# Joining the row sums of neighbouring edge tiles by a one-row addition on VectorE, and the dot products of three layers on VectorE

### Which function is being tuned?

```python
es, ev = h_s[edge_src], h_v[edge_src]
m_s1 = w1 * es * e0
m_s2 = w4 * einsum('eci,ei->ec', ev, e1) * _inv(3)        # the dots
m_v1 = (w2 * es)[:, :, None] * e1[:, None, :]
m_v2 = w3[:, :, None] * ev * e0[:, :, None]
m_v3 = w5[:, :, None] * cross(ev, e1[:, None, :]) * _inv(2)
agg_s = segment_sum(concat([m_s1, m_s2]), edge_dst, n)     # the row sums
agg_v = segment_sum(concat([m_v1, m_v2, m_v3]), edge_dst, n)
...
x = layernorm(x + layer(x))
```

### What does the change do?

The order of the rows in a tile's sums is changed: the last sum goes to partition 0, where the first row of every tile lies, and the sum that was in row 0 goes to partition 127. VectorE can then add the tile's last sum to the first row of the next tile's messages by itself (`join`), multiplied by 1 or 0 (`JOINS`), before TensorE sums that tile; the products with `CAR` and their one-hot matrices are gone. The sum of a tile now waits for its join, the join for the sum of the tile before. ScalarE copies a tile's sums after the next tile's join has read them. In layers 1 to 3 the products of the dots are formed by VectorE (`dot_products`) and not by GpSimd. In layer 0 the rescaling of the last sum uses one partition, and one more tiny product fetches the running maximum of a group's last edge.

```diff
@@ GpSimd, prepare, layers 1 to 3
-                before(pool, "d_dt", L, i, u)
-                dot(XG[:, u, :, 2 * S:2 * S + V3], DOT[:, :, 0:V3], i, u, "d_er", "l_dot")
                 if L in L12:
+                    on(pool, "d_er", L, i, u)
                     pool.tensor_tensor(XG[:, u, :, 0:S], ...
@@ TensorE, sum_rows
-                pe.matmul(to, SEL[:, u, q, :], MSG[:, u, q, 0:MW[L]], start=True, stop=False, skip_group_check=True)
-                if q:
-                    on(pe, "a_sum", L, i, u, per=Q, k=q - 1)
-                    prev = M[:, u, q - 1, 0:MW[L]]
-                else:
-                    prev = M[:, 1 - u, Q - 1, 0:MW[L]] if L else MPS[:, 0:MW[L]]
-                pe.matmul(to, CAR[:, u, q, :], prev, start=False, stop=True, skip_group_check=True).then_inc(sems["p_sum"], 1)
+                on(pe, "d_join", L, i, u, per=Q, k=q)
+                pe.matmul(to, SEL[:, u, q, :], MSG[:, u, q, 0:MW[L]], start=True, stop=True, skip_group_check=True).then_inc(sems["p_sum"], 1)
@@ ScalarE, sum_rows
-                on(act, "p_sum", L, i, u, per=Q, k=q)
+                if q < Q - 1:
+                    on(act, "d_join", L, i, u, per=Q, k=q + 1)
+                else:
+                    on(act, "p_sum", L, i, u, per=Q, k=q)
@@ VectorE
+            def dot_products(i, u):
+                before(dve, "d_dt", L, i, u)
+                on(dve, "d_er", L, i, u)
+                dve.tensor_tensor(xd(DOT[:, :, 0:V3]), xd(XG[:, u, :, 2 * S:2 * S + V3]), bd(ER[:, u, :, 0:3]), ALU.mult).then_inc(sems["d_dm"], 1)
...
-                dve.tensor_tensor(CAR[:, u, :, :], cols, CARRY[:, tables, tiles].unsqueeze(2).broadcast_to([P, Q, P]), ALU.is_equal).then_inc(sems["d_car"], 1)
+            def join(i, u, q):
+                n = MW[L]
+                if q:
+                    on(dve, "p_sum", L, i, u, per=Q, k=q - 1)
+                    sum_before = O[0:1, q - 1, MAT[L]:MAT[L] + n]
+                elif L:
+                    on(dve, "d_v1", L, i, u)
+                    before(dve, "a_sum", L, i, u, per=Q)
+                    sum_before = M[0:1, 1 - u, Q - 1, 0:n]
+                else:
+                    on(dve, "d_mps", L, i, u)
+                    on(dve, "d_msg", L, i, u)
+                    sum_before = MPS[0:1, 0:n]
+                first_row = MSG[0:1, u, q, 0:n]
+                dve.scalar_tensor_tensor(first_row, sum_before, JOINS[0:1, tables, bass.ds((i * 2 + u) * Q + q, 1)], first_row,
+                                         ALU.mult, ALU.add).then_inc(sems["d_join"], 1)
@@ VectorE, body of layers 1 to 3
                 vectors(MSG[:, u, :, sw:sw + V3], i, u, 1, 0, sw + V, L in L12, L in CROSS)
+                join(i, u, 0)
                 if more:
                     j, v = i + u, 1 - u
                     silu(j, v)
-                    scalar_products(j, v)
+                    join(i, u, 1)
+                    first_products(j, v)
+                    join(i, u, 2)
+                    join(i, u, 3)
+                    vector_products(j, v)
...
                 if more:
                     cross_products(j, v)
+                if more2:
+                    dot_products(i + 1, u)
+                if more:
                     selectors(j, v)
                 if more2:
                     dot(i + 1, u)
```

More of the change, by code:

```diff
@@ L152, in build @@
         G = sb("G", [P, 2, Q, TW])
-        MC = sb("MC", [P, 2, Q, H])
+        MC = sb("MC", [P, 2, Q + 2, H])
         ENDS = sb("ENDS", [P, ET])
@@ L158, in build @@
         LAST = sb("LAST", [P, 2, ET])
-        CARRY = sb("CARRY", [P, 2, ET])
+        JOINS = sb("JOINS", [1, 2, ET])
         ROW_TO = sb("ROW_TO", [P, 2, ET], I32)
@@ L203, in build @@
         last2 = tmp("last2", [HP, 2, 2 * P])
-        carry2 = tmp("carry2", [HP, 2, 2 * P])
+        joins2 = tmp("joins2", [HP, 2, 2 * P])
         link2 = tmp("link2", [HP, 2 * P])
@@ L234, in build @@
         SEL = tmp("SEL", [P, 2, Q, P])
-        CAR = tmp("CAR", [P, 2, Q, P])
         KN = tmp("KN", [P, 2, Q])
@@ L302, in build @@
         events(ALL, "p_xts", "p_xtv", "p_hs", "p_hv", "p_wab", "p_w3", "p_out", "p_sum",
-               "a_xts", "a_xtv", "a_s2", "a_v", "a_sum", "d_p1", "d_p3", "d_car", "d_er",
-               "d_tb1", "d_v1", "l_dot", "d_dt")
+               "a_xts", "a_xtv", "a_s2", "a_v", "a_sum", "d_p1", "d_p3", "d_sel", "d_join", "d_er",
+               "d_tb1", "d_v1", "d_dt")
+        events(ZERO, "l_dot")
+        events(CONV, "d_dm")
         events(CONV, "p_hid", "a_hid", "a_msg_s", "d_kc")
@@ L308, in build @@
         events((3,), "d_sq", "l_rn", "d_rhat")
-        events(CROSS, "p_w5", "d_p5", "a_dx1", "l_c1", "d_w1")
+        events(CROSS, "p_w5", "d_p5", "d_w1")
         events(ZERO, "p_xtd", "a_xtd", "d_mean", "d_cent", "a_sq", "d_st", "d_var", "l_rstd", "d_xn", "l_rb",
@@ L312, in build @@
                "p_ta", "p_tv", "a_ta", "a_tv", "d_mf", "d_mb", "p_mc",
-               "a_mc", "d_sub", "a_exp", "d_res", "a_res", "d_mps", "p_out2", "a_hs", "d_hs", "a_dx2",
-               "l_c2", "d_tb2", "d_w2", "d_v2", "d_msg", "d_rden", "d_mn",
+               "a_mc", "d_sub", "a_exp", "d_res", "a_res", "d_mps", "p_out2", "a_hs", "d_hs",
+               "d_tb2", "d_w2", "d_v2", "d_msg", "d_rden", "d_mn",
                "p_fs", "p_fv", "a_fs", "a_fv", "p_g", "a_g")
@@ L576, in prep_vector @@
             dve.tensor_tensor(prev_eq[:, :, :], here, key2[:, :, 0:2 * P], ALU.is_equal).then_inc(run_step, 1)
-            dve.memset(carry2[:, :, :], -1.0).then_inc(run_step, 1)
+            dve.memset(joins2[:, :, :], 0.0).then_inc(run_step, 1)
             dve.wait_ge(run_step, ROW_STEPS["equal"])
-            dve.scalar_tensor_tensor(row_to2[:, :, :], next_eq[:, :, :], BIG, here, ALU.mult, ALU.add).then_inc(run_step, 1)
+            for r in range(2):
+                next2 = next_eq[:, r, :].rearrange("p (h n) -> p h n", h=2)
+                here2 = key2[:, r, 1:2 * P + 1].rearrange("p (h n) -> p h n", h=2)
+                to2 = row_to2[:, r, :].rearrange("p (h n) -> p h n", h=2)
+                for to, at in ((slice(1, P - 1), slice(1, P - 1)), (slice(0, 1), slice(P - 1, P)), (slice(P - 1, P), slice(0, 1))):
+                    ins = dve.scalar_tensor_tensor(to2[:, :, to], next2[:, :, at], BIG, here2[:, :, at], ALU.mult, ALU.add)
+            ins.then_inc(run_step, 1)
             dve.memset(same_tile[:, :, :], 0.0).then_inc(run_step, 1)
@@ L588, in prep_vector @@
             place4 = place2[:, :, :].rearrange("p r (h n) -> p (r h) n", h=2)
-            dve.scalar_tensor_tensor(place4, same_tile[:, :, :].rearrange("p r (h n) -> p (r h) n", h=2), 1.0,
-                                     con[0:HP, K_IOTA:K_IOTA + P].unsqueeze(1).broadcast_to([HP, 4, P]), ALU.subtract, ALU.mult).then_inc(run_step, 1)
+            same3 = same_tile[:, :, :].rearrange("p r (h n) -> p (r h) n", h=2)
+            dve.tensor_scalar(place4[:, :, 0:1], same3[:, :, 0:1], 1.0, float(P - 1), ALU.subtract, ALU.mult)
+            dve.memset(place4[:, :, P - 1:P], 0.0)
+            dve.scalar_tensor_tensor(place4[:, :, 1:P - 1], same3[:, :, 1:P - 1], 1.0,
+                                     con[0:HP, K_IOTA + 1:K_IOTA + P - 1].unsqueeze(1).broadcast_to([HP, 4, P - 2]), ALU.subtract, ALU.mult).then_inc(run_step, 1)
             dve.wait_ge(run_step, ROW_STEPS["parts"])
@@ L596, in prep_vector @@
             dve.wait_ge(run_step, ROW_STEPS["scan"])
-            last4 = last2[:, :, :].rearrange("p r (h n) -> p r h n", h=2)
             prev4 = prev_eq[:, :, :].rearrange("p r (h n) -> p r h n", h=2)
-            carry4 = carry2[:, :, :].rearrange("p r (h n) -> p r h n", h=2)
-            dve.scalar_tensor_tensor(carry4[:, :, :, P - 1:P], last4[:, :, :, 0:1], -1.0, prev4[:, :, :, 0:1], ALU.add, ALU.mult).then_inc(run_step, 1)
+            joins4 = joins2[:, :, :].rearrange("p r (h n) -> p r h n", h=2)
+            dve.tensor_copy(joins4[:, :, :, 0:1], prev4[:, :, :, 0:1]).then_inc(run_step, 1)
             dve.tensor_scalar(link2[:, :], prev_eq[:, 0, :], 1.0, -NEG, ALU.subtract, ALU.mult).then_inc(run_step, 1)
-            dve.wait_ge(run_step, ROW_STEPS["link"])
-            dve.tensor_scalar(carry4[:, :, :, P - 1:P], carry4[:, :, :, P - 1:P], -1.0, -1.0, ALU.mult, ALU.add).then_inc(run_step, 1)
             dve.wait_ge(turned, 1)
@@ L608, in prep_vector @@
                 dve.tensor_scalar(LAST[:, r, :].rearrange("p (t h) -> p t h", h=2), pairs[:, 0, :, :], -1.0, None, ALU.mult).then_inc(tables_ready, 1)
-                dve.tensor_copy(CARRY[:, r, :].rearrange("p (t h) -> p t h", h=2), pairs[:, 1, :, :])
+                dve.tensor_copy(JOINS[:, r, :].rearrange("p (t h) -> p t h", h=2), pairs[0:1, 1, :, :])
                 dve.tensor_copy(ROW_TO[:, r, :].rearrange("p (t h) -> p t h", h=2),
@@ L670, in prep_tensor @@
             pe.matmul(F[3][:, V:2 * V], W("vst2"), W("wg"), start=True, stop=True).then_inc(setup_done["pe"], 1)
-            pe.wait_ge(run_step, ROW_STEPS["link"] + 1)
```

(51 more changed lines are left out.)

### What did one profiled run look like?

How to read it: one execution, slowest core, us unless ns; L and a number is a source line. 1 busy time by engine, 2 the same in 40 slices (tenths; PEclk the granted TensorE clock), 3 DMA queues, 4 the chain that set the end, 5 groups by cost and what they waited for, 6 DMA issues and landing times.

```text
span 6106.2 us, 104002 instructions
## 1 busy us (share of the span) xinstructions
PE 4533.0 (74%) x25080; PEld 3497.3 (57%) x25080; DVE 4255.9 (70%) x12496; ACT 2593.6 (42%) x6202; POOL 4221.4 (69%) x6461
## 2 busy tenths in 40 slices
PE   7788647777777774007999877689987768888676
PEld 3577636666666663004666577556656755555676
DVE  8888748888888885555666599744437755555687
ACT  0355413333333332443334377544436743333576
POOL 1477646666666664886777588788867867777587
PEclk6999968888888886558999888799999889999888
DMA  9644421111111113992222277522228842222687
GB/s 419 209 110 110 91 33 40 39 38 39 39 39 37 39 39 93 279 277 67 61 63 60 75 246 254 177 72 72 70 79 264 267 133 71 71 71 67 206 267 225
DMA packets 662849, 749.14 MB, mean 123 GB/s; under 512 B 272149, under 2 KB 505843, under 8 KB 656104
## 3 DMA queue, kind: packets, MB, share of 16 engines
q1 hardware_dynamic: 563560, 583.00, 31.9%
q0 software_dynamic: 99200, 165.16, 9.8%
HBM read 454.36 MB, written 311.60 MB: 125 GB/s over the span
## 4 chain that ended last, share of the span: by engine, by line
POOL 31%; PE 24%; issue 23%; DVE 9%; DMA 5%; SPq 4%; ACT 3%; POOLq 1%; DVEq 0%; ACTq 0%
POOL sb_XG L807 6%; POOL sb_RS L1736 4%; POOL agg_dst L888 4%; PE ps_f L923 4%; POOL agg_src L888 3%; SPq L440 3%; DMA sb_GN<-agg_dst 2%; PE ps_o L1003 2%; PE ps_o L997 2%; PE ps_o L986 2%; POOL sb_DOT L817 2%; POOL sb_SQ L1726 2%; POOL sb_RST L845 2%; POOL sb_RS L1730 1%; PE ps_o L982 1%
## 5 line engine op out<-in xcount | busy, mean ns | idle before, releaser
L1689 ACT ACTIVATE sb_XI<-sb_XI,sb_NM,sb_RS 128x160 f32<-128x160 f32 x1600 | 701.6, 509 | 361.0 <-POOL sb_NM L1738 360.1
L1174 ACT COPY sb_M<-ps_o 128x192 f32<-128x192 f32 (+2 forms) x800 | 244.7, 306 | 860.6 <-PE ps_o L1003 857.6
L997 PEld LDWEIGHTS ps_o<-sb_MSG,sb_SEL 128*128 128x128 f32 x1600 | 307.3, 218 | 440.9 <-issue 440.9
L997 PE MATMUL ps_o<-sb_MSG,sb_SEL 128*128 128x192 f32 (+2 forms) x1600 | 452.5, 369 | 112.9 <-issue 96.3
L888 POOL DMA_INDIRECT agg_dst<-sb_M,sb_IDX x400 | 412.9, 1032 | 148.6 <-issue 131.8
L807 POOL DMA_INDIRECT sb_XG<-x_a,sb_A x400 | 415.8, 1040 | 131.3 <-issue 116.0
L1640 PE MATMUL ps_f<-sb_con,sb_XI 128*128 128x128 f32 x1200 | 214.4, 307 | 326.5 <-DMA sb_GN<-agg_dst 201.6
L1736 POOL TENSOR_TENSOR sb_RS<-sb_RS,sb_con 128x4 f32<-128x4 f32 x400 | 422.7, 1057 | 33.4
L1651 PE MATMUL ps_o<-sb_w,sb_NTa 128*128 128x160 f32 (+1 forms) x2400 | 434.7, 334 | 2.7 <-ACT sb_NTz L1677 2.7
L1003 PE MATMUL ps_o<-sb_M,sb_CAR 128*128 128x192 f32 (+2 forms) x1500 | 416.9, 362 | 17.6 <-ACT sb_M L1174 0.2
L1310 DVE TENSOR_TENSOR sb_P<-ps_f,sb_S 128x512 f32<-128x512 f32 x200 | 137.9, 690 | 417.0 <-PE ps_f L923 417.0
(11 more groups left out here) (252 smaller groups left out, 13782.2 us busy)
## 6 DMA issues: line engine op xcount, KB each, us to landing
x_a<-sb_XI SPq DMA_DIRECT2D x200, 328.0 KB, 2.5
sb_XI<-x_a SPq DMA_DIRECT2D x200, 328.0 KB, 3.3
sb_GN<-agg_dst SPq DMA_DIRECT2D x200, 320.0 KB, 4.0
agg_dst<-sb_zeros SPq DMA_DIRECT2D x25, 1536.0 KB
agg_src<-sb_zeros SPq DMA_DIRECT2D x25, 1536.0 KB
sb_GN<-agg_dst SPq DMA_DIRECT2D x100, 384.0 KB, 3.8
sb_GN<-agg_src SPq DMA_DIRECT2D x100, 384.0 KB, 3.8
sb_XI<-x_in SPq DMA_DIRECT2D x100, 328.0 KB, 3.6
```

The costliest lines, as they stand in the source:

```text
L997: pe.matmul(to, SEL[:, u, q, :], MSG[:, u, q, 0:MW[L]], start=True, stop=False, skip_group_check=True)
L1689: ins = act.activation(XI[:, v, q, 0:C], XI[:, v, q, 0:C], ACT.Identity, scale=RS[:, b, q:q + 1], bias=NM[:, b, q:q + 1])
```

### How long did it take before?

| what | value |
|---|---|
| median of 3 runs | 6099.92 us (6098.67 to 6102.46) |
| the profiled execution: its own time, span | 6107.98 us, 6106.2 us |
| mean granted clock of TensorE | 0.873 of full speed |
| busy: TensorE, VectorE, ScalarE, GpSimd | 74%, 70%, 42%, 69% |
| chain that ended last: GpSimd, TensorE, issue, VectorE | 31%, 24%, 23%, 9% |
| edges of layer 0, 700 to 2300 us: TensorE, VectorE, GpSimd busy | 1176.79, 1253.27, 996.94 us |
| second product `CAR` (L1003), all layers | 416.9 us busy, 362 ns each |
| scatter of a tile (L888, from `M`) | 1032 ns each |
| VectorE addition of 128x192 out of PSUM (L1761, node stage) | 392 ns each |

### Did it help?

The edit cost 1.6% of the run time.

The changed kernel is slower: 6201.32 us (median of 4 runs, 6196.21 to 6207.73) against 6101.19 us before (6098.67 to 6104.42). The ratio is 1.0163, with a 95% interval of 1.015 to 1.0177.

What follows compares the result with a forecast made beforehand. GpSimd was taken to bound layer 2 and its floor to limit the gains; layers 1 to 3 gain 175 us, layer 0 loses 60 us: 6100 - 175 + 60 = 5985 us, 8 times in 10 between 5910 and 6065 us.

Steps and rivals of the forecast that it cites:

- layer 0 as a loss of 1.2 us per group: Layer 0: additions hold up VectorE's products and delay variances, GpSimd's power and normalisation by about 1.2 us per group, 60 us.
- the estimated 0.3 us: All layers: each of four one-row additions per group takes about 0.3 us, estimated from the 392 ns 128x192 addition.
- 1.3 us per group gained in layer 1: Layer 1: without the second product and GpSimd's dots, a 13.6 us group gets 1.3 us shorter; GpSimd's floor keeps the rest.
- a floor of about 11.5 us: GpSimd's queue: its remaining work limits the gain to a group time of about 11.5 us.
- the 2.1 us per group: Layer 1: TensorE gives 90.6/44 = 2.1 us of each 13.6 us group to the second product.
- 0.8 and 1.4 us per group: Layers 2 and 3: expected gains per group from removing the second product, GpSimd's dots and one VectorE comparison.
- their 0.86 us: Layers 1 to 3: the dots take 0.86 us per group on GpSimd, which the change removes.
- The 12.2 and 14.0 us: Layers 2 and 3 before the change: time per group, counting ten GpSimd instructions to a group.
- The way to the other side: All layers: round trips cost 1 us per group more; layers 1 to 3 gain nothing, layer 0 loses 110 us: 6190 us; slower 0.08.

### Why was the prediction wrong?

**The outcome and its cause.** A fall to 5985 us was forecast, in a range up to 6065 us; the kernel rose from 6101.19 to 6201.32 us (ratio 1.0163, interval 1.015 to 1.0177). The main cause is the round trip that the change puts between any two sums of a group of four tiles in layer 0: TensorE's sum, VectorE's one-row addition, TensorE's next sum. Layer 0 went from 30.66 to 34.14 us per group, 174 us over 50 groups. With the second product put back in layer 0 alone it took 30.67 us per group and the kernel 6039.88 us, against 6090.11 us of the kernel before on that chip. With the additions left in but not waiting for the sums, layer 0 took 31.22 us. So of 3.48 us per group 2.92 us are the waits with what hangs on them (ScalarE's copies were freed in the same run), and 0.56 us is left for the additions themselves and all else.

**The step that failed: layer 0 as a loss of 1.2 us per group.** It was seen that the additions would hold up VectorE's products and push the variances, GpSimd's power and the normalisation back. The term was 60 us; it measured 174 us by the group times (170.3 us by the stretch). Its 1.2 us per group are as much as four additions of the estimated 0.3 us; the additions alone took 1.50 us, and so in effect nothing stood there for waits. Two things were missing.

1. The round trip itself. In the groups read, a tile of sums took 1.50 us in the changed kernel: 0.92 us of sum, 0.38 us of addition and the hops. Two products and a copy by ScalarE had taken 1.30 us per tile, because the product with `SEL` of one tile ran while ScalarE copied the tile before. So TensorE's stretch of sums was 5.19 us on average, after 4.66 us, although half of its products were gone, and VectorE waited 1.56 us per group inside it. What stands behind the additions on VectorE came later: the variances, which need no sum, began 5.00 us behind the messages and not 1.73 us, and GpSimd's power 6.89 us and not 3.62 us.
2. TensorE's clock. In the sums TensorE was busy 3.17 of 5.60 us, before 5.11 of 5.20 us; in the outputs behind them the granted clock then was 0.65 and not 0.90, and these outputs took 6.3 us where they had taken 4.7 (from the first to the end of the last: 1598.39 to 1604.73 us, before 1523.31 to 1528.04 us). The prediction said nothing of the outputs or of the clock. With products that nothing reads put ahead of the sums, which brought the mean clock of the layer back from 0.79 to 0.86, a group gave back 1.43 us; 2.05 us stayed, with outputs of 5.83 us on average, for 6.29 us in the changed kernel and 4.39 us before. The levels are 0.50 and 1.00 in the rows, 1.2 and 2.4 GHz. The Trainium skill, "TensorE: Matmul & The Clock Gate", Part 1, calls the lower one the state of an idle engine that activity releases; the trace agrees, by the rows just given.

How much of the 2.92 us is VectorE's queue and how much the clock is not shown: the added products shortened the sums as well as the waits, and they take TensorE's time. In the run without the waits longer outputs cost little: they still took 5.55 us, 1.16 us more than before, and the group only 0.56 us more.

**The step that failed: 1.3 us per group gained in layer 1.** Measured: +0.03 us. GpSimd's queue, a floor of about 11.5 us, was named as the limit; it was not. GpSimd stood 1.37 us per group waiting for VectorE before and 1.43 us after, and its queue without the dots came to 12.3 us of busy and issue time, mostly because its gathers took 1194 ns instead of 1032 ns. TensorE was busy 585.98 of 600 us before. Of the 2.1 us per group that the prediction gave to the second product only 1.2 us of busy time went (13.3 to 12.1 us per group): products overlap in the rows, so that before their lengths added up to 671 us in those 586 us. What is left is a chain: outputs, ScalarE's copy, VectorE's messages, the first addition, the sum. The first addition lengthens it: on average over 43 groups the outputs begin 8.34 us before the first sum, where it had been 7.77 us. From the first sum to the next outputs are left 5.33 us, where it had been 5.87 us. So 0.54 us won there stand against 0.57 us lost in the chain. The 5.33 us are not less because the products of `HID` wait (0.48 us per group, before 0.23 us) and the fourth sum waits for a round trip. Without the waits between the sums, the first addition kept, layer 1 took 12.69 us: the round trips ate 0.98 us per group.

**Half right: layers 2 and 3.** Forecast 0.8 and 1.4 us per group, measured 0.70 and 0.62 us. That GpSimd's queue bound layer 2 and that the dots on it were worth about their 0.86 us is shown: the queue is full there before and after (busy and issue 539.8 of 540 us, then 499.6 of 500 us), and with the dots put back on GpSimd, the additions kept, layers 2 and 3 went up by 0.85 and 0.82 us. The 12.2 and 14.0 us that the prediction took for a group, from counts of instructions, were 11.86 and 13.70 us. In layer 3 the term was too large because the additions cost there: without their waits it took 11.99 and not 13.08 us, and with the dots moved alone and no additions 12.81 us.

**The gain was given to the wrong part.** The sum credited the missing second product and the moved dots together. With the dots moved alone, all sums as before, the kernel was faster (6040.3 against 6094.6 us, ratio 0.9918); with the additions alone and GpSimd's dots it took 6287.15 us beside 6090.11 us. A gain came with the additions in one place only, layer 2 with the dots already moved (11.50 to 11.16 us), where GpSimd's queue is full in both kernels and its instructions got shorter.

**Near the total, in part by luck.** The way to the other side that the prediction named was round trips 1 us per group dearer in every layer, with layers 1 to 3 gaining nothing, layer 0 losing 110 us and 6190 us in all; being slower at all had a chance of 0.08. The mechanism, the round trip, is the one that the runs show. The total came close because two errors cancel: layer 0 lost 174 us and layers 2 and 3 still gained 58 us. Its own sum is also loose: 1 us less per group in layers 1 to 3 leaves a gain of 25 us and makes 6185 us, while no gain at all makes 6210 us.

### What carries over to other kernels?

Taking a product off TensorE and giving its work to another engine is not a saving if the two now alternate: count one full round trip per step (here 1.50 us for 0.92 us of sum and 0.38 us of addition) and compare it with the old step's distance, not with its busy time. The waiting engine pays for such a chain with everything that stands behind the waiting instruction (here variances that began 5.00 us behind the messages and not 1.73 us); look at what is queued there before putting a dependent instruction ahead of it. Before an engine's queue is named as a floor, look whether it waits: a queue that stands 1.4 us per group for another engine is not the limit. When a change bundles two parts, price each by itself: one simple move, the dots off a full queue, was worth 0.8% alone and was hidden under a loss of 174 us in one layer.

### What did the runs show of the hardware that was not expected?

- An addition of one row costs what one of 128 rows does: out of PSUM 401 ns for 1x192 and 369 ns for 1x160, against 408 ns for 128x192 and 376 ns for 128x160 in the node stage of the kernel before (the 392 ns given for 128x192 ahead of the prediction are the mean of these two shapes). The Trainium skill, "VectorE: DVE Perf Modes", section "Why `tensor_reduce` can't reduce along partition axis", says that each of the 128 partitions is a pipeline of its own; the trace agrees: using one of them saves no time.
- Less work made TensorE slower: its products with `SEL` in layer 0 took 561 ns on average after and 457 ns before, and the first products of the outputs (128x192) 527 ns after 343 ns, at a granted clock of 0.79 and 0.86 in the layer.
- Products that nothing reads made the changed kernel faster: 32.71 against 34.14 us per group in layer 0, 6131.66 us in one run against 6201.32 us.
- The products of the dots took 979 ns on average on VectorE in layer 1, where GpSimd multiplies beside them, and 542 ns in layer 3, where it does not. In the groups read of layer 2, where they begin 0.3 us ahead of GpSimd's multiplication, they took 0.56 us.
